# A fused layer of experts, scan and experts: the norms' last step on ScalarE in place of VectorE

### What does this kernel compute?

```python
def _layernorm(x, axis=-1, eps=1e-05):
    m = jnp.mean(x, axis=axis, keepdims=True)
    v = jnp.var(x, axis=axis, keepdims=True)
    return (x - m) / jnp.sqrt(v + eps)

# ffn: 8 experts of 640 hidden units, the two with the highest sigmoid score per row,
#      their outputs weighted and summed, plus 2 shared experts that every row passes
# attn: dt = softplus(x @ Wx), B and C of 16 states; h = exp(dt * A) * h + dt * B * x
#       along each sequence; y = sum over states of h * C, plus D * x
x = x + 0.5 * ffn(layernorm(x))
x = x + attn(layernorm(x))
x = x + 0.5 * ffn(layernorm(x))      # the same weights as the first
```

### Which lines change?

VectorE still takes mean, variance and the inverse root rt. It then makes one small tensor m1 = -mean * rt, and ScalarE computes x * rt + m1, tile by tile, with rt and m1 as scale and offset operands. The wait of the second norm for the first segment's scatter moves with it.

```diff
--- before.py
+++ after.py
@@ -266,6 +266,7 @@
         s_dch = sem("s_dch")
         s_var = sem("s_var")
         s_pow = sem("s_pow")
+        s_off = sem("s_off")
         s_xn = sem("s_xn")
         s_xnp = sem("s_xnp")
         s_xnt = sem("s_xnt")
@@ -769,7 +770,16 @@
             nc.scalar.preload_act_table_set("exp_and_others")
             for step in SCHEDULE:
                 kind = step[0]
-                if kind == "T":
+                if kind == "N":
+                    k, half = NORM[step[1:]], step[2] % 2
+                    act.wait_ge(s_off, k + 1)
+                    if step[1:] == ("P", 1):
+                        act.wait_ge(s_rows[0], 16)
+                        act.wait_ge(s_sc[0], N_SC)
+                    for t in range(TT):
+                        nc.scalar.activation(xn[step[1]][:, t, :], xres[:, half * TT + t, :], ACT.Identity,
+                                             bias=m1[:, t:t + 1], scale=rt[:, t:t + 1]).then_inc(s_xn, 1)
+                elif kind == "T":
                     act.wait_ge(s_xnp, NORM[step[1:]] + 1)
                     nc.scalar.activation(xnt[:, :, :].rearrange("p d t -> p (d t)"), both_banks,
                                          ACT.Copy).then_inc(s_xnt, 1)
@@ -968,12 +978,9 @@
                 link(nc.vector.tensor_tensor(rt[:, :], rt[:, :], ve[:, :], ALU.mult))
                 link(nc.vector.tensor_scalar(rt[:, :], rt[:, :], -0.5, 1.5, ALU.mult, ALU.add))
                 link(nc.vector.tensor_tensor(rt[:, :], rt[:, :], rs[:, :], ALU.mult))
-                if kind == "P" and half == 1 and k == NORM["P", 1]:
-                    dve.wait_ge(s_rows[0], 16)
-                    dve.wait_ge(s_sc[0], N_SC)
-                for t in range(TT):
-                    nc.vector.tensor_scalar(xn[kind][:, t, :], src[:, t, :], mv[:, t, 0:1], rt[:, t:t + 1],
-                                                  ALU.subtract, ALU.mult).then_inc(s_xn, 1)
+                nc.vector.scalar_tensor_tensor(out=m1[:, :], in0=mv[:, :, 0], scalar=-1.0, in1=rt[:, :],
+                                               op0=ALU.mult, op1=ALU.mult).then_inc(s_off, 1)
+                dve.wait_ge(s_off, k + 1)
 
             def route_scores(s):
                 dve.wait_ge(s_cst, 16 * N_CST)
```

### Where does the old version spend its time?

How to read it: one execution, slowest core, us unless ns; L and a number is a source line. 1 busy time by engine, 2 the same in 40 slices (tenths; PEclk the granted TensorE clock), 3 DMA queues, 4 the chain that set the end, 5 groups by cost and what they waited for, 6 DMA issues and landing times.

```text
span 591.1 us, 11072 instructions
## 1 busy us (share of the span) xinstructions
PE 532.3 (90%) x4376; PEld 428.8 (73%) x4377; DVE 324.0 (55%) x650; ACT 161.0 (27%) x336; POOL 232.2 (39%) x209
## 2 busy tenths in 40 slices
PE   2999999999977999998898799998896599999995
PEld 2999999546865998446795688953495599974583
DVE  3644538221173999988276499998662433222223
ACT  1101122122116445543111744454220111112220
POOL 1050100400502999994523399999217100000031
PEclk9999999999989899999799999999999699999998
DMA  8999971211213456530311444662113200111112
GB/s 239 400 408 350 388 294 37 99 37 38 80 28 111 96 136 148 146 94 32 114 54 55 111 117 123 151 148 79 55 39 115 73 26 19 37 37 37 38 46 72
DMA packets 43575, 69.56 MB, mean 118 GB/s; under 512 B 5217, under 2 KB 26209, under 8 KB 43521
## 3 DMA queue, kind: packets, MB, share of 16 engines
q1 hardware_dynamic: 34368, 53.47, 29.4%
q0 software_dynamic: 3712, 10.62, 5.1%
q10 hardware_dynamic: 5440, 4.72, 2.5%
HBM read 50.05 MB, written 18.74 MB: 116 GB/s over the span
## 4 chain that ended last, share of the span: by engine, by line
PE 55%; POOL 11%; DVE 11%; another core or an unknown queue 8%; issue 8%; ACT 5%; ACTq 1%; DMA 1%; POOLq 0%; DVEq 0%
PE ps L469 26%; PE ps L494 10%; PE ps L484 7%; POOL region L873 6%; DVE ps L947 6%; PE ps L507 6%; POOL xnt L886 4%; PE ps L513 1%; DVE hh L952 1%; PE ps L658 1%; PE ps L628 1%; PE ps L518 1%; DVE xres L1057 1%; PE ps L618 1%
## 5 line engine op out<-in xcount | busy, mean ns | idle before, releaser
L469 PE MATMUL ps<-xt,w_gu 128*128 128x128 f32 x1760 | 216.1, 283 | 19.1 <-ACT xt L708 18.0
L469 PEld LDWEIGHTS ps<-xt,w_gu 128*128 128x128 f32 x1760 | 210.3, 198 | 29.0 <-ACT xt L708 23.9
L908 DVE SCALAR_TENSOR_TENSOR hb<-hb,ps 128x640 f32<-128x640 f32 x68 | 55.5, 816 | 180.1 <-ACT hb L693 180.1
L494 PE MATMUL ps<-w_dn,hb 128*128 128x256 f32 x520 | 123.7, 383 | 7.6 <-issue 3.8
L494 PEld LDWEIGHTS ps<-w_dn,hb 128*128 128x128 f32 x520 | 95.5, 191 | 20.3 <-issue 5.4
L857 POOL DMA_INDIRECT region<-yg_rows,ypos x32 | 30.7, 960 | 179.0 <-DMA yg_rows<-ob 170.5
L693 ACT ACTIVATE hb<-ps 128x640 f32<-128x640 f32 x68 | 47.4, 697 | 191.3 <-PE ps L469 122.5
L947 DVE TENSOR_TENSOR_SCAN ps<-ps,region 128x512 f32<-128x512 f32 x64 | 78.2, 1222 | 8.6 <-ACT ps L766 8.4
L886 POOL TENSOR_TENSOR xnt<-xnt,hh 128x512 f32<-128x512 f32 x64 | 81.9, 1280 | 1.2 <-DVE hh L952 1.2
L484 PE MATMUL ps<-w_gu,xt 128*32 128x512 f32 (+2 forms) x768 | 75.8, 524 | 2.6 <-ACT xt L708 1.6
L873 POOL TENSOR_TENSOR region<-region,bcb 128x512 f32<-128x512 f32 x44 | 56.3, 1281 | 21.2 <-DVE region L1106 17.4
(11 more groups left out here) (100 smaller groups left out, 324.6 us busy)
## 6 DMA issues: line engine op xcount, KB each, us to landing
bcb<-bc_rows SPq DMA_DIRECT2D x22, 512.0 KB, 5.2
xg<-xg_rows SPq DMA_DIRECT2D x44, 128.0 KB
w_gu<-in_wg SPq DMA_DIRECT2D x8, 640.0 KB, 9.1
w_gu<-in_wu SPq DMA_DIRECT2D x8, 640.0 KB, 10.2
w_dn<-in_wd SPq DMA_DIRECT2D x8, 640.0 KB, 11.0
region<-bc_rows SPq DMA_DIRECT2D x10, 512.0 KB, 4.8
xg_rows<-bcb SPq DMA_DIRECT2D x2, 2176.0 KB, 16.1
yg_rows<-ob ACTq DMA_DIRECT2D x20, 128.0 KB, 4.4
```

The costliest lines, as they stand in the source:

```text
L469: last = nc.tensor.matmul(gup(p)[:, c * P:(c + 1) * P], w_gu4[:, e, k, c * P:(c + 1) * P], x, start=(k == 0), stop=(k == KC - 1))
L494: ins = nc.tensor.matmul(outp(p), hb[:, p, c * P:(c + 1) * P], w_dn4[:, e, c, :], start=(c == 0), stop=(c == IC - 1))
L908: nc.vector.scalar_tensor_tensor(out=h, in0=h, scalar=1.0, in1=gup(p)[:, 0:I], op0=ALU.add, op1=ALU.mult).then_inc(s_a, 1)
```

### How long did it take before?

| | |
|---|---|
| median of 3 runs | 593.8 us (589.86 to 596.3) |
| the profiled execution's own time | 592.87 us |
| its span in the trace | 591.1 us |
| mean granted TensorE clock | 0.972 |
| TensorE matmuls busy | 532.3 us (90%) |
| VectorE busy | 324.0 us (55%), 650 instructions |
| ScalarE busy | 161.0 us (27%), 336 instructions |
| GpSimd busy | 232.2 us (39%) |
| chain of waits | PE 55%, POOL 11%, DVE 11%, another core or an unknown queue 8%, issue 8%, ACT 5% |

### Faster or slower?

The kernel now needs 1.9% more time.

| | before | after |
|---|---|---|
| median | 596.54 us (10 runs) | 606.52 us (603.45 to 610.59, 10 runs) |
| ratio to the kernel before | | 1.019 (95% interval 1.0147 to 1.0234), or 11.3 us |
| the profiled execution's own time | 592.87 us | 609.55 us |
| its span | 591.1 us | 607.8 us |
| its mean granted clock | 0.972 | 0.947 |

The change made the kernel 1.9% slower, nearly twice what was forecast. The two traces lie 16.7 us apart: the profiled execution of before was one of its quicker ones and that of after one of its slower ones, so the traces say where time goes and the ratio says how much.

A forecast was written before the change was run, and what follows sets the result against it. It took the chain of waits as mostly TensorE, with each norm waiting on others. The terms 0.5 + 2.4 + 1.3 + 2.0 summed to 6.2 us, or 600.0; it predicted 599.8 us, range 595.2 to 604.2.

The forecast's parts named there:

- The larger cost is the queue.: At each norm, ScalarE's later tanh and copies wait behind the norm; claimed to cost more than the norm ending 0.6 us later.
- The sum: Delays at all six norms added: 0.5 + 2.4 + 1.3 + 2.0 = 6.2 us, or 600.0.
- The norm on ScalarE, 0.42 us for each of its four tiles, 1.7 together: Each norm: 1.7 us against VectorE's 1.38, plus 0.25 for offset and crossing; it ends 0.6 us later.
- The two norms ahead of the scans, 2.4 us: Ahead of each scan, tanh and copy follow the norm, so the turned norm is copied 1.2 us later; twice, 2.4.
- The third routed norm, 1.3 us: Copy of turned hidden rows delayed as at the fourth, but a following transfer wait hides part: 1.3 us.
- The fourth routed norm, 2.0 us: Copy of turned hidden rows starts near 424.4, not 422.44, delaying the down matmuls: 2.0 us on TensorE, then routing.
- the first two, 0.5 together: First two routed norms, under weights loading and TensorE's slack: 0.5 us together.
- The rival: Transfer waits and VectorE's freed 1.4 us per norm hide routed norms' delay; only scan norms cost; 595.5 us, within 1% (chance 0.49).

### Why was the prediction wrong?

It forecast plus 6.2 us, and 11.3 were measured; on the 593.8 us that it started from this gives 605.1, above its range, which ended at 604.2. What is shown to be the main cause is ScalarE's program order: the change puts the norm ahead of copies and tanhs whose inputs are ready earlier. TensorE waits for them 2.65 and 2.40 us at the third and fourth routed norm (the norm ahead of a segment of experts), and the matmuls behind these waits ran at a lower granted clock (0.61 in place of 1.00 behind the first). With the norms kept on ScalarE but moved behind that tile work, the kernel took 2.9 us more than before in place of 11.3. A difference of two kernels is known here to about 3.5 us.

- **"The larger cost is the queue."** Right, and in the places named. Moving all six norms behind the tile work gave back 8.4 of the 11.3 us. Moving only the two ahead of the scans gave back 1.3, which is within the noise, so about 7 us belong to the four routed ones.
- **The sum had no term for TensorE's clock.** This is the step that failed. The forecast added each stall once, as if the matmuls behind it ran as before. In the trace they did not. The 40 down matmuls of the tiles behind the third and fourth routed norm took 3.45 and 4.01 us in place of 2.37, and the first projections of the two scans 2.77 and 3.20 in place of 1.88. The router's and the next 32 gate matmuls behind the fourth took 2.74 and 6.26 us in place of 1.92 and 3.82. With the two later groups at the third norm and the first scan that slowed too, this is 9.5 us in that one execution, whose clock of 0.947 was the lowest that the changed kernel showed (median 0.957). Over the runs it is less, and there are three readings of it:
  - Filling TensorE's idle time with 80 transposes that nobody reads made the changed kernel 6.5 us faster, with no wait removed. This is an upper reading, as the clock rose to 0.973, above the 0.966 of before.
  - The order alone (norms on VectorE, ScalarE waiting for them) and the dearer norm alone (on ScalarE, out of the way) cost 2.9 us each, which leaves 5.5 for the two together. The longer stalls are 1.5 of it, so 4 are left.
  - In the trace with the idle time filled, the stretches with norms grew by 7.8 us over those of before, which leaves an estimated 3.5 of the 11.3.

  The clock is thus worth some 3.5 to 6.5 us, where the sum had nothing.
- **The norm on ScalarE, 0.42 us for each of its four tiles, 1.7 together.** Too low: it took 586 ns a tile and 2.07 us for four. With the new small operation the norm ends 0.9 us later than before counted from the same point, not 0.6. This lengthened each stall, from the 1.91 and 1.66 us seen with VectorE's norm in the same place to 2.65 and 2.40.
- **The two norms ahead of the scans, 2.4 us, as the tanh and the copy now stand between norm and scan.** With the idle time filled the two stretches grew by 1.1 us each, 2.2 together: well sized. With the clock as it fell in the changed kernel they grew by 2.7 and 2.4.
- **The third routed norm, 1.3 us, as "a transfer wait follows and hides part".** It hid nothing. With the stall filled the norm's stretch grew by 2.7 us, and the stretch with the transfer wait behind it took 31.11 us before, 31.21 after and 31.02 with the stall filled. The transfers are issued behind this same norm: the first scatter started 21.5 us behind the router's matmuls before and 22.1 after, so the wait moved with them. Next to the clock this is the term that was most wrong.
- **The fourth routed norm, 2.0 us, and the first two, 0.5 together.** They came to 2.2 us with the idle time filled, and to 0.7 and 1.1 for the first two, with it filled and without. At the second norm the copy that releases the next tile's gate matmuls came 0.78 us too late for TensorE's slack.
- **The rival, in which transfer waits hide the routed norms' whole delay and the time stays at 595.5.** It did not come about, as the transfers moved with the norm. Its own sum was also low: the two scan norms at their 2.4 us give 596.2.

What stays open is how the 2.9 us with the norms behind the tile work divide between the longer norm and the clock, which over those runs was 0.960 against 0.966. The transposes were not tried in the kernel before, so how much of the 6.5 us it could have had as well is not known.

### What carries over to other kernels?

Work moved to a little used engine is inserted into that engine's order, and the price is set by what stands behind it there and is ready earlier; 28% busy says nothing about it. Put the moved work behind the pieces that TensorE waits for: here that is the difference between 11.3 and 2.9 us. When a change opens idle time on a TensorE that bounds the kernel, count the matmuls behind the gap at the lower clock as a case of its own, and if the gap can't be closed, try filling it.

### What did the runs show of the hardware?

- Transposes that nobody reads, put into stalls on TensorE, made a kernel faster: 1.019 times the time of before without them, 1.012 with 20 in each of two stalls (the intervals just overlap), 1.008 with 40 more around two further waits, where the clock over the runs was 0.973 in place of 0.957.
- Costs did not add: 2.9 us and 2.9 us apart, 11.3 together, and only 1.5 us of the 5.5 between are longer stalls.
- The fall of the clock varies between executions at the same idle time: 2.40 us were followed by down matmuls of 4.01 us in one trace and 2.39 us by 2.37 us in another; ahead of the scan's projections 1.2 us were followed by 1.88 us in one and 3.59 in another. Behind a stall of 1.66 us the down matmuls kept 2.37 us, and the router's and 32 gate matmuls behind the next wait, of 1.65 us, took 2.54 and 6.46 in place of 1.92 and 3.82.
